# Causal attention on one core: score, maximum and mask matmuls as four strips of 32 output partitions

**Trace summary.** How to read it: one execution, slowest core, us unless ns; L and a number is a source line. 1 busy time by engine, 2 the same in 40 slices (tenths; PEclk the granted TensorE clock), 3 DMA queues, 4 the chain that set the end, 5 groups by cost and what they waited for, 6 DMA issues and landing times. The chain is left out here.

```text
span 1474.2 us, 24906 instructions
## 1 busy us (share of the span) xinstructions
PE 1321.9 (90%) x7558; PEld 611.1 (41%) x7558; DVE 1170.0 (79%) x2228; ACT 755.2 (51%) x1036; POOL 277.1 (19%) x319
## 2 busy tenths in 40 slices
PE   4288936999999999999999999999996899999998
PEld 1145511333333333333333333333322566666665
DVE  4888767888888887888887788888942888888885
ACT  2255600666666665666665666666674333333332
POOL 3411050100100100100100100100103333333342
PEclk8589955999999999999999899999997899999999
DMA  5046696000600701601701600700001111111100
GB/s 158 0 136 185 183 158 81 5 6 21 93 10 25 86 10 25 87 10 28 83 10 25 88 6 20 95 7 5 9 9 33 36 33 43 43 34 41 43 26 18
DMA packets 115130, 74.13 MB, mean 50 GB/s; under 512 B 75336, under 2 KB 108106, under 8 KB 115018
## 3 DMA queue, kind: packets, MB, share of 16 engines
q1 hardware_dynamic: 111306, 69.57, 25.0%
q10 hardware_dynamic: 3712, 3.15, 0.8%
HBM read 47.13 MB, written 25.56 MB: 49 GB/s over the span
## 5 line engine op out<-in xcount | busy, mean ns | idle before, releaser
L861 DVE TENSOR_REDUCE part_max<-banks 128x1 f32<-128x512 f32 (+3 forms) x1120 | 688.8, 669 | 132.6 <-PE banks L804 76.7
L899 ACT ACTIVATE probs<-banks 128x1024 f32<-128x1024 f32 (+3 forms) x640 | 542.9, 895 | 383.5 <-PE banks L819 382.4
L804 PE MATMUL banks<-k_in,q_in 96*128 96x512 bf16 (+3 forms) x1280 | 408.1, 363 | 50.2 <-PEq L357 12.1
L819 PE MATMUL banks<-q_in,k_in 99*128 99x512 bf16 (+3 forms) x1280 | 336.9, 350 | 6.5 <-DMA q_in<-neg_rows_dram 5.1
L782 PE MATMUL banks<-probs,v_in 128*32 128x512 f32 (+3 forms) x2560 | 301.2, 542 | 2.1 <-POOL probs L952 1.4
L804 PEld LDWEIGHTS banks<-k_in,q_in 96*128 96x128 bf16 x1280 | 114.3, 98 | 362.7 <-DVE part_max L861 239.9
L952 POOL TENSOR_SCALAR_AFFINE_SELECT probs<-probs 128x512 f32<-128x512 f32 x128 | 81.2, 634 | 813.3 <-ACT probs L899 813.3
L819 PEld LDWEIGHTS banks<-q_in,k_in 99*128 99x128 bf16 x1280 | 113.1, 98 | 118.6 <-ACT probs L899 25.8
L807 PE MATMUL banks<-mask_q,identb 128*128 128x128 bf16 x512 | 103.1, 226 | 0.0
L1316 PE MATMUL banks<-wdT_g,h2T 128*128 128x256 f32 (+1 forms) x384 | 94.9, 389 | 4.2 <-ACT h2T L1248 4.2
L782 PEld LDWEIGHTS banks<-probs,v_in 128*32 128x32 f32 x2560 | 50.7, 108 | 105.2 <-issue 89.6
(11 more groups left out here) (138 smaller groups left out, 1159.5 us busy)
## 6 DMA issues: line engine op xcount, KB each, us to landing
q_in<-q_parts SPq DMA_DIRECT2D x48, 192.0 KB, 10.8
k_in<-k_parts SPq DMA_DIRECT2D x48, 192.0 KB, 12.0
q_parts<-parts SPq DMA_DIRECT2D x16, 384.0 KB, 2.9
k_parts<-parts SPq DMA_DIRECT2D x16, 384.0 KB, 5.7
v_quads<-vs SPq DMA_DIRECT2D x32, 128.0 KB, 3.9
v_stage<-v_quads SPq DMA_DIRECT2D x8, 512.0 KB, 4.2
y_quads<-ys SPq DMA_DIRECT2D x32, 128.0 KB, 2.0
yt<-y_quads SPq DMA_DIRECT2D x32, 128.0 KB, 2.3
```

The lines of the kernel that those rows point to most:

```text
L804: mm = pe.matmul(banks[:, bank, at:at + keys], q_in[0:KR, first + i, q0:q0 + P], k_in[0:KR, first + i, j * GT:j * GT + keys], start=True, ...
L819: mm = pe.matmul(sT[:, h, lo:GT], k_in[:, buf * QUAD + h, kt * P:(kt + 1) * P], q_in[:, buf * QUAD + h, qb * GT + lo:(qb + 1) * GT], start ...
L861: dve.reduce_max(part_max[:, qb % 2, h0:h0 + nh, t, j:j + 1], banks[:, bank, 0:nh * keys].rearrange("p (h k) -> p h k", h=nh), AX.X).then_ ...
L899: act.activation(probs[:, s % 2, 2 * p:2 * p + 2, lo:GT], sT[:, 2 * p:2 * p + 2, lo:GT], ACT.Exp)\
```

**Timings so far.**

- time, median of 3 runs: 1478.49 us (1476.97 to 1480.41)
- the profiled execution: 1476.84 us, span 1474.2 us
- TensorE matmul (PE) busy: 1321.9 us (90%), 7558 instructions
- TensorE weight load (PEld) busy: 611.1 us (41%), 7558 instructions
- VectorE (DVE) busy: 1170.0 us (79%)
- ScalarE (ACT) busy: 755.2 us (51%)
- GpSimd (POOL) busy: 277.1 us (19%)
- mean granted clock of TensorE: 0.946

**Task.**

```python
q = q.reshape(B, T, H, hd).transpose(0, 2, 1, 3)      # B=2, T=2048, H=16, hd=16
k = k.reshape(B, T, H, hd).transpose(0, 2, 1, 3)
v = v.reshape(B, T, H, hd).transpose(0, 2, 1, 3)
att = jnp.einsum('bhqd,bhkd->bhqk', q, k) * hd ** (-0.5)
att = jnp.where(causal[None, None], att, -jnp.inf)
att = jax.nn.softmax(att, axis=-1)
y = jnp.einsum('bhqk,bhkd->bhqd', att, v)
```

**Modification.** Each matmul of `max_unit` (scores and mask) and of `scores` is written as four. Each takes 32 of the 128 stationary columns, streams the same moving tile, and writes 32 of the 128 output partitions, with `tile_position=(0, c)`. The products, the order of the work and the semaphores stay as they were; the transposes (`turn_y` and that of the negated maxima) keep the whole array.

```diff
+STRIP = 32
+STRIPS = range(0, P, STRIP)
...
                 for i in range(nh):
                     at = i * keys
-                    mm = pe.matmul(banks[:, bank, at:at + keys], q_in[0:KR, first + i, q0:q0 + P],
-                                   k_in[0:KR, first + i, j * GT:j * GT + keys], start=True, stop=not diagonal)
+                    for c in STRIPS:
+                        mm = pe.matmul(banks[c:c + STRIP, bank, at:at + keys], q_in[0:KR, first + i, q0 + c:q0 + c + STRIP],
+                                       k_in[0:KR, first + i, j * GT:j * GT + keys], start=True, stop=not diagonal,
+                                       tile_position=(0, c))
                     if diagonal:
-                        mm = pe.matmul(banks[:, bank, at + keys - P:at + keys], identb[:], kept["mask_q"][:],
-                                       start=False, stop=True)
+                        for c in STRIPS:
+                            mm = pe.matmul(banks[c:c + STRIP, bank, at + keys - P:at + keys], identb[:, c:c + STRIP],
+                                           kept["mask_q"][:], start=False, stop=True, tile_position=(0, c))
                 mm.then_inc(sQ_mm, 1)
...
                 for h in (2 * p, 2 * p + 1):
-                    mm = pe.matmul(sT[:, h, lo:GT], k_in[:, buf * QUAD + h, kt * P:(kt + 1) * P],
-                                   q_in[:, buf * QUAD + h, qb * GT + lo:(qb + 1) * GT], start=True, stop=True)
+                    for c in STRIPS:
+                        mm = pe.matmul(sT[c:c + STRIP, h, lo:GT], k_in[:, buf * QUAD + h, kt * P + c:kt * P + c + STRIP],
+                                       q_in[:, buf * QUAD + h, qb * GT + lo:(qb + 1) * GT], start=True, stop=True,
+                                       tile_position=(0, c))
                 mm.then_inc(sT_mm, 1)
```

**Effect.** Change in run time: +0.97%.

The kernel with strips takes 1492.38 us (median of 4, 1490.51 to 1494.8) beside 1477.73 us of the kernel before (1476.92 to 1480.41): ratio 1.0097, 95% interval 1.0082 to 1.0111, 14.7 us slower.

What follows compares the result with a forecast made beforehand. TensorE was taken to set the pace, with VectorE close behind. 77 us of drains less 10 for added instructions and 17 for VectorE gave 50 us gained, hence 1428 us, 8 in 10 between 1385 and 1475.

Steps and rivals of the forecast that it cites:

- a drain at each change of array shape, 0.24 us a step: TensorE, switches between whole-array and strip matmuls: 0.24 us lost in each of 320 steps, 77 us, removed by the change.
- the gaps that it read: Around the value products: they come 0.10 us late, and the matmul after them starts 0.14 us late.
- 77 us of drains, of which 50 arrive: Whole kernel: 77 us of drains removed, less 10 and about 17 us of losses, leaves 50 us gained.
- 10 us for the added instructions: Masks and 128-column pieces, where streams are short: 9216 added matmuls and 9216 loads cost 10 us.
- 17 us for VectorE: VectorE, 152 us idle from 220 to 1100 us: maxima collide with full buffers more often, about 17 us lost.
- The feared floor of 30 ns an instruction: TensorE's sequencer, strips and value products: about 29,700 instructions need 890 us alone; time about 1530 us; slower overall 0.21.

**Why the prediction was wrong: the matmuls gained nearly as forecast, the supply of instructions was left out.**

The cause of the slower kernel: TensorE runs out of instructions while the next quad's queries and keys are being loaded. With the load's traffic left out the strips took 1427.5 us, with it 1492.4; the whole-array kernel took 1473.2 us without and 1476.3 to 1477.7 with. So the load costs the strips 65 us and the whole array 3 to 5 us. The 46 us that the strips gain in the matmuls are more than used up, and some 15 us of loss stay, as measured (14.7).

- *Strips take away a drain at each change of array shape, 0.24 us a step.* Right for the gaps that it read. The matmul behind 512-column value products starts 0.85 us after them instead of 1.00, and the 0.10 us ahead of them is gone. The Trainium skill, in "TensorEngine Tiling (Array Packing)", section "Tiling Modes", says "Changing tiling mode (not just tile) drains the TensorE". By that rule the change would be faster by what the drains cost, and the trace agrees as far as the matmuls go.
- *77 us of drains, of which 50 arrive, after 10 us for the added instructions and 17 us for VectorE.* Near in size, in part by luck: without the load's traffic the strips gain 45.7 us, but the deductions went elsewhere. In these two kernels the distance from one value product to the next shrank by 0.17 us on average in 255 of 318 cases and by nothing in the other 63. TensorE's waits for VectorE's maxima grew from 16.7 to 18.3 us, where 17 us of loss had been set aside. Some 6 us went to the transposes of the outputs, 32 groups that stay on the whole array and now stand among strips: they start 0.31 us after the strips ahead of them (0.22 after whole-array matmuls), and the next scores start 0.20 us after their last one (0.11). The rest was not taken apart. That the strips without the load's traffic came out at the forecast 1428 us is therefore partly chance.
- *The added instructions cost 10 us where streams are short.* Wrong. With instructions at hand, four loads and four strips of 128 columns start every 59 ns, as a whole-array pair of 60 ns did. The feared floor of 30 ns an instruction isn't there: these came 7 ns apart over 64 instructions, and in the same kernel the densest stretch of 1024 matmuls and loads took 23.6 us, 23 ns each.
- *The step that failed:* the added matmuls and loads were costed at the moment of issue alone, and nothing was put down for bringing them to the engine. Instructions come as blocks of 16 KB through the transfer engines, 133 in the kernel after and 61 before. TensorE with strips used up a block about every 7 us. While a quad's load kept all 16 transfer engines busy from 371 us on, no block came until after 383 us; TensorE stopped at 379.8 us in the middle of a call, with no wait in the program, and went on at 386.9, 1.9 us after the block had landed. In the whole-array kernel blocks were late too, up to 27.5 us apart, but there one lasts some 17 us, and TensorE never stopped for them within a quad.
- *Shown by runs:* the whole-array matmuls cut into nearly as many pieces, without new strips, stalled too, in one case again after the fifth of eight (37.4 us of issue in all with the loop ends, 1531 us in a single run). The strips with the same load issued in 12 portions took 1452.5 us, 1.8% faster than the kernel before, while the whole array with it took 1473.1. With most of the load's bytes left out the stalls were gone but for 6.4 us at the loop's ends. In the strips and in the cut whole array every stall away from the loop ends is over 1.2 to 2.0 us after an instruction block has landed. Between two such stalls, where no loop end lies between them, TensorE issued whole blocks of 256: 256, 3840 or 4096 instructions with strips, 3072 in the cut whole array.
- *The size:* of the 65 us, 44 are idle time put down to issue (44.1 and 6.1, less the 6.4 that stay without the load). The clock is low after each stall too: behind the ten stalls TensorE worked 45.9 us in all at 0.50, the 1.2 GHz level, where four strips of 512 columns took 0.43 us (388.64 to 389.07) instead of 0.22. That is about 23 us of work lost (an estimate: half of the 45.9). The two make 67 us, within 2 us of the 65.

The Trainium skill, in "Runtime: NRT & Kernel Launch", section "Instruction fetch mechanics", describes refills in 16 KiB blocks of 256 instructions through a transfer queue and calls the cost of crossing a block "mostly hidden". The trace agrees on the blocks (2.18 MB in 133; 72 more for 18,432 more instructions). It also shows when the cost is not hidden: 7.0 us at one crossing, under a load that filled the transfer engines.

**What to carry to other kernels.**

A rewrite that multiplies instructions has to be checked against their supply. Divide the instructions of the busiest engine by 256 (18,432 more instructions came in 72 more blocks here), and find how long a block lasts. Compare that with the longest distance between two blocks while a large load runs, and look at the instruction queue in those stretches. With blocks up to 27.5 us apart a kernel that used one in 17 us did not stall; with up to 17.4 us apart one that used one in 7 us did. An idle stretch put down to issue, in the middle of a group of like matmuls, that returns with each round of a large load is this stall. Issue a large load in portions, or keep the instruction count low; here the strips gained only once the load was issued in portions or left out.

**What the runs showed that was not expected.**

- Two 3 us stalls at loop ends are in all versions, strips or not (5.6 us before, 6.4 us for strips without the load's traffic). They too end behind an instruction block: in the kernels before and after one lands in each, 1.5 to 1.7 us before TensorE goes on.
- Four strips of 32 columns with a common moving tile cost what one whole-array matmul costs, down to 128 moving columns (59 ns against 60 ns), in spite of eight instructions for two.
- Issuing the load in portions helped the strips by 40 us, though the bursts hardly got shorter: the transfer engines were over 90% busy for 17 to 20 us a quad, against 19 to 21 us with the load in one go. What fell is the longest distance between two blocks, from 17.4 to 12.5 us. Why a block waits less when fewer transfers are issued at once was not shown. 23.9 us of issue stayed, 6 us of it at the loop ends.
